# A decoder layer on one core: five rounds of the threshold search in each of three shared-expert batches, where three rounds stood in each of five

## The edit

`PER` goes from 3 to 5, so `SEARCHED` goes from 5 to 3. The two added rounds of a batch are placed between the pieces of its VectorE and TensorE work that were there already. The rounds are 15 as before, and all that is computed is the same.

```diff
     BITS, DIGIT, LINKS = 30, 2, 6
     TRIED = 2 ** DIGIT - 1
-    ROUNDS, PER = BITS // DIGIT, 3
+    ROUNDS, PER = BITS // DIGIT, 5
     SEARCHED = ROUNDS // PER
...
                 hidden(now, 0)
                 if searching:
                     take_bit(val, 0)
+                    try_bit(val, 1)
                 hidden_lo(now, 0)
-                if searching:
-                    try_bit(val, 1)
-                hidden(now, 1)
-                norm_t(nxt, 0)
-                hidden_lo(now, 1)
                 if searching:
                     take_bit(val, 1)
                     try_bit(val, 2)
+                hidden(now, 1)
+                norm_t(nxt, 0)
+                if searching:
+                    take_bit(val, 2)
+                    try_bit(val, 3)
+                hidden_lo(now, 1)
                 norm_t(nxt, 1)
+                if searching:
+                    take_bit(val, 3)
+                    try_bit(val, 4)
                 v.wait_ge(y_mm, now.done(1, 1))
...
                 if searching:
-                    take_bit(val, 2)
+                    take_bit(val, 4)
...
                         last.then_inc(done, 1)
                     if searching:
-                        count_tokens(val, n)
+                        count_tokens(val, 2 * n)
                     if n == 0:
                         norm_t(nxt, 0)
+                        if searching:
+                            count_tokens(val, 1)
                 pe.wait_ge(acc_ready, now.done(1, SEED))
...
                     if n == 0:
                         norm_t(nxt, 1)
+                        if searching:
+                            count_tokens(val, 3)
                 last.then_inc(y_mm, 1)
                 if searching:
-                    count_tokens(val, 2)
+                    count_tokens(val, 4)
```

## The computation

```python
flat_x = x.reshape(T, D)                              # T = 4096, D = 512
shared_sum = _ffn(flat_x, shared_w1, shared_w2)       # (x1 * silu(x2)) @ w2, F = 256
gate_logits = flat_x @ gate_w + expert_bias           # 7 experts
aff = jax.nn.sigmoid(gate_logits)
_, topk_idx = jax.lax.top_k(aff, 2)
mask = (topk_idx[:, :, None] == jnp.arange(E_r)[None, None, :]).any(axis=1)
score = jnp.where(mask, aff, -1.0).T
_, sel_idx = jax.lax.top_k(score, capacity)           # capacity = 4096 // 7 = 585 per expert
kept = jnp.take_along_axis(mask.T, sel_idx, axis=1)
w = jnp.where(kept, jnp.take_along_axis(aff.T, sel_idx, axis=1), 0.0)
out = jax.vmap(_ffn)(flat_x[sel_idx], routed_w1, routed_w2)
routed_sum = jnp.zeros_like(flat_x).at[sel_idx].add(out * w[:, :, None])
return (shared_sum + routed_sum).reshape(B, S, D)
```

## Where the time went without the edit

| what | before |
|---|---|
| median of 3 runs | 3246.49 us (3246.11 to 3247.65) |
| the profiled execution: its own time / its span | 3246.34 us / 3244.5 us |
| busy share of the span: PE, DVE, ACT, POOL | 93%, 67%, 50%, 22% |
| mean granted TensorE clock | 0.963 |

### Profiler output for the unedited kernel

The page is one execution under the profiler, slowest core; times in us unless marked ns, Lnnn a source line. Parts: engine busy times, 40 slices in busy tenths (PEclk is TensorE's granted clock), DMA queues, the critical chain, the costliest instruction groups (busy, mean ns, idle before and its releaser), DMA issues. The chain is left out here.

```text
span 3244.5 us, 60256 instructions
## 1 busy us (share of the span) xinstructions
PE 3020.1 (93%) x19878; PEld 2708.2 (83%) x19878; DVE 2177.2 (67%) x6588; ACT 1615.7 (50%) x4336; POOL 713.2 (22%) x738
## 2 busy tenths in 40 slices
PE   5999999999999994899999999999999996869798
PEld 5889889898889883888888888888888886858697
DVE  5666666666666664677777777777777776684333
ACT  4444444444444443555555555555555553423354
POOL 1000000000000000333333333333333331006266
PEclk8999999999999997999999999999999997589899
DMA  3000000000000004000000000000000004303366
GB/s 133 20 19 19 19 19 19 26 32 19 19 19 19 19 19 152 21 26 26 26 26 26 26 26 26 13 26 26 26 18 21 26 26 149 112 32 120 130 166 152
DMA packets 87523, 149.71 MB, mean 46 GB/s; under 512 B 10511, under 2 KB 24463, under 8 KB 86977
## 3 DMA queue, kind: packets, MB, share of 16 engines
q1 hardware_dynamic: 77328, 132.38, 11.6%
q0 software_dynamic: 10160, 16.93, 2.4%
HBM read 97.88 MB, written 60.70 MB: 49 GB/s over the span
## 5 line engine op out<-in xcount | busy, mean ns | idle before, releaser
L989 ACT ACTIVATE b_pr<-b_pr,b_top 128x256 f32<-128x256 f32 x518 | 259.6, 502 | 237.9 <-DVE b_top L1129 237.5
L544 POOL TENSOR_TENSOR a_res<-a_res,a_bp 128x512 f32<-128x512 f32 x32 | 40.9, 1280 | 1112.5 <-DVE a_pr L449 1112.5
L1272 POOL TENSOR_TENSOR b_qp_lo<-b_qplain,b_qp_hi 128x256 fp32r<-128x256 f32 x130 | 95.6, 736 | 759.8 <-ACT b_qplain L971 759.8
L340 ACT ACTIVATE a_pr<-a_pr,a_top 128x128 f32<-128x128 f32 x259 | 104.2, 402 | 282.0 <-DVE a_top L439 282.0
L1129 DVE CUSTOM_DVE_ANT_0 b_pr<-b_s_ps,b_mask 128x256 f32<-128x256 f32 x518 | 198.6, 420 | 46.9 <-PE b_s_ps L1381 39.6
L1144 DVE TENSOR_TENSOR b_pt_lo<-b_t_ps,b_pt_hi 128x512 fp32r<-128x512 f32 x258 | 178.3, 691 | 54.2 <-ACT b_pt_hi L995 39.9
L995 ACT ACTIVATE b_pt_hi<-b_t_ps 128x512 fp32r<-128x512 f32 x258 | 154.0, 597 | 116.3 <-PE b_t_ps L1391 113.9
L103 PE MATMUL b_o_ps<-b_wvo_hi,b_z_hi 128*128 128x512 f32 x512 | 210.3, 411 | 0.0
L103 PE MATMUL a_o_ps<-a_wp_hi,a_y_hi 128*128 128x512 f32 x512 | 204.3, 399 | 0.0
L105 PE MATMUL a_o_ps<-a_wp_hi,a_y_lo 128*128 128x512 f32 x512 | 202.8, 396 | 0.0
L104 PE MATMUL a_o_ps<-a_wp_lo,a_y_hi 128*128 128x512 f32 x512 | 202.1, 395 | 0.0
(11 more groups left out here) (374 smaller groups left out, 11032.6 us busy)
## 6 DMA issues: line engine op xcount, KB each, us to landing
e_xin<-xg SPq DMA_DIRECT2D x8, 1300.0 KB, 9.9
b_xin<-x SPq DMA_DIRECT2D x18, 512.0 KB, 3.9
b_ctr<-in_ctx_t SPq DMA_DIRECT2D x18, 512.0 KB, 4.7
xg<-s_zeros SPq DMA_DIRECT2D x7, 1300.0 KB, 16.2
a_xin<-in_x SPq DMA_DIRECT2D x17, 512.0 KB, 3.3
a_res<-in_x SPq DMA_DIRECT2D x16, 512.0 KB, 4.0
x<-a_res SPq DMA_DIRECT2D x16, 512.0 KB, 2.7
b_res<-x SPq DMA_DIRECT2D x16, 512.0 KB, 3.6
```

The lines of the kernel that those rows point to most:

```text
L989: last = act.activation(pr[n][:, t, :], pr[n][:, t, :], ACT.Exp, bias=top[n][:, t:t + 1], scale=-1.0, accum_out=rsum[n][:, t:t + 1])
```

## Forecast, written ahead of the run

VectorE was taken to bound the search batches, TensorE those without search. The search saves 8.5 us, two batches running alone add 20.4: +11.9 us in sum, so 3258 us, range 3254 to 3262.

## Timing with the edit

About level: a run takes 0.44% more time than it did.

| what | before | after |
|---|---|---|
| median of 9 runs | 3246.02 us (3242.19 to 3247.65) | 3258.85 us (3254.18 to 3267.28) |
| ratio, 95% interval | | 1.0044 (1.0033 to 1.0055) |
| the profiled execution: its own time / its span | 3246.34 / 3244.5 us | 3263.22 / 3261.4 us |
| mean granted TensorE clock | 0.963 | 0.961 |

The change made the kernel slower by 0.44%. The medians lie 12.8 us apart; the ratio, which is estimated from all runs, stands for 14.3 us (10.7 to 17.9).

The account below looks back on a forecast made before the run.

Parts of the forecast that it names:

- Batches without search cost 10.18 us each and end the stage: Shared-expert batches after routing: TensorE-bound, 10.18 us each, ending the stage; two more run alone, adding 20.4 us.
- VectorE bounds the search batches, so their TensorE work was hidden: Search batches: VectorE busy 13.65 of 14.57 us; moved batches' TensorE work had been hidden for 4.2 us of its time.
- A round costs VectorE 3.45 us wherever it stands: Search rounds on VectorE: unchanged at 3.45 us each, 0.92 for the take and 2.53 for the try.
- Five-round batches of 22.5 us, 1.9 more for the first, 69.4 us in all: Changed search: three batches at 22.5 us plus 1.9 take 69.4 us against 77.9 before, 8.5 us less.
- The mechanism was named: Five-round search batches: at a lower TensorE clock the second half of the hidden matmuls arrives up to 2 us late.
- the batch that was taken for the sum: Fourth search batch before, 14.57 us: three rounds are 10.35, the other 4.2 the shared expert's share and short waits.
- The first batch was said to cost 2.5 us more: First search batch: cost 2.5 us more than the rest before and should again.
- Earlier routing gains nothing: Routing after the search: done earlier, it only starts the scatter earlier, which has slack.
- +11.9 forecast: Whole change: 8.5 us less in the search and 20.4 us more for two batches running alone, +11.9 us in sum.

## Looking back

### Why the prediction was right, and where a term was short

The kernel became slower by 12.8 us in the medians (ratio 1.0044, 1.0033 to 1.0055), at 3258.85 us; 3258 was forecast. The main cause is that two shared-expert batches left the shelter of VectorE's search and now stand on the path with their full TensorE time: 20.1 us more after the routing, against 4.6 us less in the search.

- **Batches without search cost 10.18 us each and end the stage.** Right. Two more of them added 20.1 us in the profile (12 in 121.89 us after, 10 in 101.78 before). With two batches left out of the changed kernel, the way from the start of the search to the last batch fell by 20.5 us.
- **VectorE bounds the search batches, so their TensorE work was hidden.** Right in the main. With two thirds of the product matmuls taken out of the search batches, the search of the kernel before fell only from 77.9 to 72.6 us, and that of the changed one from 73.3 to 65.5. With these light matmuls in both, the changed form was still slower by 12.7 us (ratios to before 1.0015 and 0.9976). What was not hidden, 5.3 us and 7.8 us, is nearly all time in which VectorE waited for late products.
- **A round costs VectorE 3.45 us wherever it stands.** Right: 3.39 us in the third batch after. By the Trainium skill (VectorE: DVE Perf Modes, section "The TRN2 errata — SBUF-src ops pay a fixed extra latency per instruction") an fp32 addition of two tensors on VectorE takes a fixed part plus one that grows with its elements; worked out by its formula, that is an estimate of 391 ns for the 224 elements of one comparison. The trace agrees: the 45 comparisons of the changed kernel took 381 to 393 ns, the median 384.
- **Five-round batches of 22.5 us, 1.9 more for the first, 69.4 us in all.** This term was too small, by 3.9 us: the three took 26.6, 24.1 and 22.6 us, 73.3 in all, and 73.3 again in the run with two batches left out. So the search gave back 4.6 us and not 8.5. The mechanism was named, that matmuls come late at a lower clock, but it was sized at 0.8 us a batch (22.5 against 21.5 + 0.25). TensorE waited up to 3.4 us at a time for a count, ran at 0.69 to 0.71 of its full clock in two of the three batches, and VectorE then waited 7.6 us in six places for the hidden products. With matmuls put into those waits the clock rose to 0.96, and the batches took 24.3, 21.6 and 21.3 us: late matmuls had cost 2.3, 2.5 and 1.3 us, and 21.5 plus 0.25 is the length of a batch in which the clock is kept up. A sign of it stood in the kernel before: the batch that was taken for the sum, 14.57 us, ran at a clock of 0.95, and two others took 15.9 and 15.7 us at 0.83 and 0.84. The first batch was said to cost 2.5 us more, yet the sum adds 1.9; it cost 2.6 with the waits filled. The Trainium skill (TensorE: Matmul & The Clock Gate, section "Why this matters for your kernels") asks that bursts of matmuls not be parted by long idle gaps, or throughput drops in mid-kernel. The run with filled waits agrees, 6.2 us of search for 32 unused matmuls in each batch; the kernel before adds that its clock fell as well, with no wait for a count over 1.9 us.
- **Earlier routing gains nothing.** Right: the last scatter issued 2.8 us earlier (5.0 counted from the stage's first load), 48 us ahead of the last addition.
- **The rest was unlike in the two profiles, not in the kernels.** The profiled changed execution began the stage 2.2 us late with the same code ahead, and ran the routed experts 1.1 us faster. The touched parts sum to +16.1 us against +11.9 forecast: 3.9 of the gap is the search, 0.6 the routing, less 0.3 in the two batches. The medians differ by 12.8 us and the ratio stands for 14.3, with 10.7 to 17.9 in its interval. Both sums lie in it, and that the forecast time was met within 1 us is partly luck: a term was 3.9 us too small and the spread of the runs hid it.

What stays open: the difference between +16.1 us in the profile and 12.8 in the medians, or 14.3 by the ratio. Both profiles of the five-round search show 73.3 us; whether it is shorter in some of the runs without a profile was not seen.

### What to carry to other kernels

When a serial job on one engine is laid over independent work of another, count what is left uncovered: a batch in which the serial job bounds the time hides the other engine's work, and packing the job into fewer batches lengthens the uncovered rest by a full batch each (10.2 us) while it saves only the batch's own share of the bounding engine (3.5 us of VectorE here). So it is worth trying to spread such a job until the two engines balance, as long as what waits for its end has slack; no run here had fewer than three rounds in a batch. If TensorE must wait often for small results in such a stretch, look at its granted clock there: TensorE's waits cost nothing by themselves here, but the late matmuls that came with the low clock added 4.8 us to VectorE's waits for products (7.6 us against 2.8 with the waits filled).

### What the runs showed of the hardware beyond that

Matmuls whose results are not read shortened the search by 6.2 us. They stood in waits of 2 to 3.4 us for counts; with them the granted clock of the stretch was 0.96, without them 0.76. With a third of the product matmuls and nothing in the waits it was 0.50 over all 65.5 us, and no wait for a count was longer than 2.7 us.

The same stretch of unchanged code varied between executions. From the stage's first load to the first compare of the search, the normalization and the logits, it took 107.05 us in the changed kernel, 104.20 with two batches left out, and 110.20 with the filling matmuls. These are its windows of all engines in that order:

```profile
2725.27:2832.32 107.05, 77.37 (x392) 76.41 (x392) 68.24 (x248) 41.33 (x50) 0.00 (x0) 0.53 0.51 182
```
```profile
2723.41:2827.61 104.20, 74.42 (x392) 73.37 (x392) 68.19 (x247) 41.11 (x50) 0.00 (x0) 0.55 0.54 187
```
```profile
2723.85:2834.05 110.20, 80.48 (x392) 79.53 (x392) 68.17 (x247) 41.44 (x50) 0.00 (x0) 0.52 0.51 177
```

VectorE's busy time is the same in all three; TensorE's, for the same instructions, goes with its granted clock, 0.55 in the shortest and 0.52 in the longest. In this stretch it stays near its lower level, and when it rises for a while a group of four tiles takes 7.5 us instead of 10.1 (granted clock 0.69 against 0.50, in the run with two batches left out). Six microseconds of spread, half of what the change cost, so arise ahead of the code that was changed. Whether this makes most of the spread between runs was not measured: the profiled execution with 110.20 us lies 4.7 us above its kernel's median and the one with 104.20 lies 2.5 below, but that of the changed kernel, with 107.05, lies 4.4 above.
